# A factorization-machine scorer: the parameter table's transfer behind the first four groups, and VectorE's sums for the last two chunks behind its loop

### What does this kernel compute?

```python
x_reg = x @ W_lin.T + b_lin                      # (512, 1)
emb   = x @ factors                              # (512, 16)
sum_squared = square(emb.sum(axis=1))
squared_sum = (square(x) @ square(factors)).sum(axis=1)
h = relu(emb @ W1.T + b1)                        # 128 units
h = relu(h @ W2.T + b2)                          # 64 units
y = x_reg + 0.5 * (sum_squared - squared_sum)[:, None] + h @ W3.T + b3
y = 0.5 + 5.0 * sigmoid(y)                       # 512 numbers
```

### What does the change do?

The transfer of the table `par` is issued behind those of groups 0 to 3, in place of between the second half of group 0 and group 1. The two VectorE operations that make `ge` from it stand behind the loop over the groups, ahead of the first operation that uses `ge`, in place of ahead of the loop.

```diff
@@ SyncE @@
                 if n == 0:
                     sp.dma_start(xw[:, 0, 0:FIRST], groups[0, :, 0:FIRST]).then_inc(first_loaded, 16)
                     sp.dma_start(xw[:, 0, FIRST:ROW], groups[0, :, FIRST:ROW]).then_inc(loaded[0], 16)
-                    sp.dma_start(par[:, :], params).then_inc(par_loaded, 16)
                 else:
                     sp.dma_start(xw[:, n % RING, :], groups[n]).then_inc(loaded[n % RING], 16)
+                if n == RING - 1:
+                    sp.dma_start(par[:, :], params).then_inc(par_loaded, 16)
@@ VectorE @@
-            dve.wait_ge(par_loaded, 16)
-            end_factors = par[:, C_END:C_ALL].rearrange("p (c k) -> p c k", k=W)[:, :, 0:E]
-            factor_squares(fsqe[:, :, :], end_factors).then_inc(end_fsq, 1)
-            dve.wait_ge(end_fsq, 1)
-            nc.vector.tensor_reduce(ge[:, :], fsqe[:, :, :], AX_X, ALU.add).then_inc(end_g, 1)
-
             dve.wait_ge(first_loaded, 16)
             dve.wait_ge(g_done, 1)
...
                     nc.vector.tensor_reduce(sums_at, slot, AX_X, ALU.add).then_inc(g_done, 1)
+            dve.wait_ge(par_loaded, 16)
+            end_factors = par[:, C_END:C_ALL].rearrange("p (c k) -> p c k", k=W)[:, :, 0:E]
+            factor_squares(fsqe[:, :, :], end_factors).then_inc(end_fsq, 1)
+            dve.wait_ge(end_fsq, 1)
+            nc.vector.tensor_reduce(ge[:, :], fsqe[:, :, :], AX_X, ALU.add).then_inc(end_g, 1)
             dve.wait_ge(end_loaded[0], 16)
             dve.wait_ge(end_g, 1)
```

### Where does the old version spend its time?

The page is one execution under the profiler, slowest core; times in us unless marked ns, Lnnn a source line. Parts: engine busy times, 40 slices in busy tenths (PEclk is TensorE's granted clock), DMA queues, the critical chain, the costliest instruction groups (busy, mean ns, idle before and its releaser), DMA issues.

```text
span 73.6 us, 1395 instructions
## 1 busy us (share of the span) xinstructions
PE 53.0 (72%) x515; PEld 11.2 (15%) x515; DVE 39.4 (54%) x81; ACT 29.1 (40%) x35; POOL 5.0 (7%) x14
## 2 busy tenths in 40 slices
PE   0439999667866966786697679669766966879950
PEld 0111111100101010011101001100100110015920
DVE  0004585467448546744854684476458447649920
ACT  6205055145325513531552354155235414526520
POOL 7940000000000000000000000000000000005000
PEclk9999999999999999999999999999999999999999
DMA  1899999999999999999999999999999999970000
GB/s 14 281 408 367 409 405 419 437 432 428 419 419 437 432 423 409 428 428 428 409 432 428 423 409 432 423 423 414 432 419 432 409 432 419 417 303 2 9 0 1
DMA packets 4041, 26.67 MB, mean 362 GB/s; under 512 B 452, under 2 KB 584, under 8 KB 1096
## 3 DMA queue, kind: packets, MB, share of 16 engines
q1 hardware_dynamic: 4040, 26.65, 87.9%
HBM read 26.65 MB, written 0.00 MB: 362 GB/s over the span
## 4 chain that ended last, share of the span: by engine, by line
DMA 72%; DVE 12%; PE 8%; SPq 2%; issue 2%; ACT 0%; DVEq 0%
DMA xw<-groups 72%; DVE sq L211 9%; PE emb L256 3%; PE fin L256 3%; DVE fsq L208 2%; PE h L315 2%; SPq L160 1%; SPq L158 1%; SPq L157 1%; SPq L156 1%; ACT sig L203 0%; PE emb L315 0%; DVEq L225 0%; DVE y L251 0%; PE sums L256 0%
## 5 line engine op out<-in xcount | busy, mean ns | idle before, releaser
L191 ACT ACTIVATE sq<-xw 128x1024 f32<-128x1024 f32 x24 | 25.4, 1060 | 39.1 <-DMA xw<-groups 39.1
L256 PE MATMUL emb<-sq,gz 128*18 128x512 f32 x192 | 26.6, 624 | 15.5 <-DVE gz L231 13.6
L211 DVE TENSOR_TENSOR sq<-xw 128x1024 f32<-128x1024 f32 x24 | 29.2, 1218 | 0.0
L256 PE MATMUL emb<-xw 128*17 128x512 f32 x192 | 26.2, 613 | 0.0
L208 DVE SCALAR_TENSOR_TENSOR fsq<-xw 128x64 f32<-128x64 f32 x24 | 5.4, 226 | 24.7 <-DMA xw<-groups 24.5
L256 PEld LDWEIGHTS emb<-sq,gz 128*18 128x18 f32 x192 | 4.0, 97 | 37.0 <-ACT sq L191 33.3
L256 PEld LDWEIGHTS emb<-xw 128*17 128x17 f32 x192 | 3.7, 98 | 18.1 <-DMA xw<-groups 17.2
L180 POOL TENSOR_TENSOR sqe<-xe 128x512 f32<-128x512 f32 x1 | 1.0, 1039 | 62.5 <-DMA xe<-ends 62.5
L231 DVE TENSOR_REDUCE gz<-fsq 128x4 f32<-128x64 f32 x24 | 5.1, 214 | 0.0
L208 DVE SCALAR_TENSOR_TENSOR fsqe<-par 128x32 f32<-128x32 f32 x1 | 0.2, 194 | 6.3 <-DMA par<-params 6.3
L259 PE MATMUL emb<-ones,pick 32*128 32x512 bf16 x1 | 0.6, 604 | 2.4 <-POOL ones L174 2.4
(11 more groups left out here) (39 smaller groups left out, 12.2 us busy)
## 6 DMA issues: line engine op xcount, KB each, us to landing
xw<-groups SPq DMA_DIRECT2D x23, 1058.0 KB, 8.7
xw<-groups SPq DMA_DIRECT2D x2, 529.0 KB, 4.2
xe<-ends SPq DMA_DIRECT2D x2, 256.0 KB, 9.1
par<-params SPq DMA_DIRECT2D x1, 119.0 KB, 4.6
out<-y SPq DMA_DIRECT2D x1, 2.0 KB
```

The source lines that it names most:

```text
L191: nc.scalar.activation(sq[:, r, a:b], xw[:, r, a:b], ACT.Square).then_inc(act_squared, 1)
L211: nc.vector.tensor_tensor(dst, src, src, ALU.mult).then_inc(dve_squared, 1)
L256: return nc.tensor.matmul(acc, weights, data, start=False, stop=True, skip_group_check=True)
```

### What were the times without the change?

| what | before |
|---|---|
| time, median of 3 runs (lowest to highest) | 75.22 us (74.9 to 75.61) |
| the profiled execution: its time, its span | 75.39 us, 73.6 us |
| TensorE busy | 53.0 us, 72% |
| VectorE busy | 39.4 us, 54% |
| ScalarE busy | 29.1 us, 40% |
| HBM read over the span | 26.65 MB, 362 GB/s |
| chain that ended last | DMA 72%, VectorE 12%, TensorE 8% |
| issue to landing: group, table, end chunk (median) | 8.7 us, 4.6 us, 9.1 us |

### Did it help?

New time over old: 1.0036, so close to no change.

| | before | after |
|---|---|---|
| time, median of 20 runs each (lowest to highest) | 75.27 us (74.9 to 75.61) | 75.53 us (75.33 to 76.06) |
| profiled execution: its time, its span | 75.39 us, 73.6 us | 75.34 us, 73.5 us |
| first operation of VectorE on group 1, on the last group | 9.36 us, 65.72 us | 8.32 us, 65.03 us |
| from there to the product with s2 | 4.58 us | 5.21 us |

The ratio is 1.0036, with a 95% interval of 1.0023 to 1.005: 0.27 us slower.

A forecast was written before the change was run, and what follows sets the result against it. The prediction took transfers to bound the opening and VectorE, without slack, the tail. It summed 75.22 + 0.46 (two operations) - 0.05 (overlap) - 0.03 (front gain) = 75.6 us, range 75.0 to 76.1.

The forecast's parts named there:

- The time: Whole kernel: 75.6 us, 0.5% slower; chance 0.74 of within 1%, 0.19 of slower and 0.07 of faster by over 1%.
- the tail's loss: Behind VectorE's loop: two operations on the path take 0.46 us together, perhaps 0.05 us of it hidden in overlap.
- the front's gain: Opening microseconds: groups 1 to 3 land earlier, group 4 onward unchanged; 0, at most 0.2 us gained, 0.03 us taken.
- one saturated queue: Opening transfers: the table's 119 KB only change place in a full queue, costing about 0.29 us plus 0.2 us again.
- VectorE at the start: Before the loop: VectorE gains nothing, having idled 6.31 us before the two operations, and its first group waits on TensorE.
- The strongest way to a clear loss: Middle of the steady stream: the table's short rows also delay refilling the ring's first slot, another 0.4 us, 76.1 us.

### Why was the prediction right?

The main cause of the measured 0.27 us is that the two operations behind VectorE's loop make the tail longer by more than the table's later transfer makes the front shorter. With the operations moved alone the kernel took 75.82 us, 0.54 us more than the kernel before; with the transfer moved alone (and the operations hidden in the loop) it took 74.91 us, 0.40 us less. The sum, +0.14 us, and the whole change, +0.27 us, agree within what these runs can tell apart: the intervals are 0.35 to 0.71 us for the loss and 0.04 to 0.50 us for the gain. The gain by time rests on that one program. In another one, with VectorE's loop written out twice and the operations between the two halves, the span fell by the same 0.4 us, but the time stayed at 75.32 us.

**The time: right.** Forecast were 75.6 us, 0.5% slower, and a difference within 1%; measured were 75.53 us and 0.36% slower. Two terms of the sum were too small, the tail's loss by 0.13 us and the front's gain by 0.37 us. They enter with opposite signs, so that the forecast came this near is partly luck.

**The tail: right in kind, somewhat too small.** The prediction put the two operations on the path, with 0.46 us less 0.05 us of overlap, because VectorE had no slack in that stretch. They are on it, and cost 0.54 us in the time and about 0.6 us in the traces (from the first operation on the last group to the product with s2: 4.58 us before, 5.21 us after, 5.16 us with the operations moved alone). What the step missed is why VectorE had no slack. Of VectorE's 1.42 us for the scaled squares nearly half were a wait for GpSimd, which was squaring the last chunk: without that square they take 0.74 us. In the changed kernel the first small operation falls into that wait instead: it takes 0.95 us in place of 0.19 us and ends 0.05 us behind GpSimd's square. The second operation and the whole of the scaled squares then come after it. Behind the end of GpSimd's square VectorE needs 0.54 us to the end of the scaled squares before (68.00 to 68.54 us), and 1.14 us after (67.34 to 68.48 us): 0.60 us more. With GpSimd's square left out of both kernels the tails are 4.41 and 4.44 us long: VectorE then has 0.39 us of slack ahead of the relus, and the same two operations cost 0.03 us in the traces. By time the change then gains 0.16 us (74.83 against 74.99 us) in place of losing 0.27 us. With 0.40 us from the front, that leaves up to 0.24 us that the operations may still cost there. So the sign of the whole change hangs on the square: most of the loss belongs to the two operations together with the square beside them.

**The front: mis-sized.** The prediction took 0.03 us of gain from the table's new place, 0.2 us at most, because the queue was held to be saturated and the table's bytes and short rows to cost the same wherever they stand. Moving the transfer alone gave 0.40 us. The table costs 0.35 to 0.4 us behind group 3 (the lead of the changed kernel falls from 0.99 us at group 3 to 0.64 us at group 4), but group 1 was used 1.04 us earlier. The failed step is "one saturated queue": it was not saturated yet. The DMA engines were over 90% busy in both kernels there, which the prediction took for saturation, but from 4.6 to 6.6 us they moved 384 and 356 GB/s before, and 453 and 440 after. SyncE's issues follow each other by about 0.47 us, and the table's stood ahead of that of group 1, which was issued at 2.12 us in place of 1.65 us. Holding group 1 back in the changed kernel to 2.38 us, with the table still behind group 3, brought its use to 9.59 us (9.36 us in the kernel before), the stream down to 309 and 305 GB/s in the same stretch, and the time to 76.5 us (four runs, 76.02 to 76.53 us). A delay of 0.73 us cost 0.97 us; in proportion the 0.47 us of the table's issue would cost about 0.6 us, an estimate and enough for the whole gain. The Trainium skill, "DMA: Bandwidth & Descriptors", section "Issuing engines are not separate DMA queues", calls the sequencer's time to initiate a DMA usually small relative to the DMA itself; that is so here for a group (0.47 us beside 2.56 us), but not for the table, whose issue takes longer than the 0.35 to 0.4 us that its transfer costs the stream. A later issue is shown to be enough for the gain; what part the table's short rows have in its old place was not measured by itself.

**VectorE at the start: wrong, without effect.** The prediction said that VectorE gains nothing there, since its first group waited on TensorE; the profile's row named TensorE for the last 0.18 us of idle time. In fact VectorE stood behind the table: once the operations were gone it began group 0 at 5.76 us in place of 6.91 us. That was worth nothing, though: with the operations moved alone it began at 6.01 us, and group 1 was used at 9.35 us and the last group at 65.71 us, as before (9.36 and 65.72 us).

**The strongest way to a clear loss**, that the table's short rows in the middle of the stream hold back the refill of the first slot by 0.4 us, did not occur: the table costs about that much there, but the groups had gained 1 us by then.

### What carries over to other kernels?

A stream that is bound by bandwidth later on need not be so while its queue fills: here a small transfer issued ahead of the second large one delayed all that followed, so small transfers that nobody needs soon belong behind the first large ones. Read the GB/s there, and not only the busy share. An operation that looks long in the tail may hold a wait for another engine's operation beside it: look for a neighbour that ends shortly before it does, and ask of a new operation placed ahead of it whether it runs in that wait or only passes it on. And what is moved out of a start-up should go into idle time within the loop, where it cost no measurable time in the tail here (4.61 us against 4.58 us), and not behind it.

### What did the runs show of the hardware?

- A VectorE operation with two SBUF inputs is lengthened by GpSimd's square running beside it, and the profile counts the wait as busy time: 0.19 us became 0.95 us and 0.74 us became 1.42 us, while a reduction in the same stretch took its usual 0.21 us.
- The time of a run is not its span plus a constant. With VectorE's loop written out twice the time lay 2.20 us above the span (medians of 12 runs), against 1.79 us for the kernel before, and this took back a gain of 0.4 us that the span shows in full (73.1 against 73.5 us). Where that part is spent no record shows.
